# Products of the identity with itself in TensorE's idle time, in a chain of convolution, attention and spectral stages

**Profile.** One profiled execution on the slowest core, in us unless ns is written; L12 is line 12 of the kernel. 1 busy time (PEld: TensorE's weight loads), 2 busy tenths in 40 slices (PEclk: granted clock), 3 DMA queues, 4 the chain that ended last, 5 costly groups with the idle time before them and its releaser, 6 DMA issues. The chain is left out here.

```text
span 1266.8 us, 38018 instructions
## 1 busy us (share of the span) xinstructions
PE 1154.3 (91%) x16560; PEld 865.2 (68%) x16560; DVE 764.4 (60%) x1434; ACT 630.8 (50%) x1223; POOL 247.0 (19%) x260
## 2 busy tenths in 40 slices
PE   8999997999887798899879999999999999978776
PEld 5343335877676687788666778777877889866454
DVE  2994115766765577778645656565655655566672
ACT  2997763433677555445444443444344444443351
POOL 3200001760398422222231000000100000003000
PEclk9757998998999799999979999999999999999998
DMA  5910000000000012221127300000000000042002
GB/s 115 128 17 1 1 2 1 6 2 2 2 2 1 24 47 57 52 55 44 25 65 170 74 2 2 10 10 2 2 14 6 2 2 2 2 91 45 1 1 67
DMA packets 63650, 36.48 MB, mean 29 GB/s; under 512 B 31325, under 2 KB 62109, under 8 KB 63485
## 3 DMA queue, kind: packets, MB, share of 16 engines
q1 hardware_dynamic: 63101, 32.99, 12.6%
q10 hardware_dynamic: 384, 1.07, 0.3%
HBM read 22.38 MB, written 2.21 MB: 19 GB/s over the span
## 5 line engine op out<-in xcount | busy, mean ns | idle before, releaser
L1249 PE MATMUL sp_y<-hankel,sp_ut 128*64 128x256 f16 (+1 forms) x1536 | 137.6, 272 | 0.0
L1397 DVE TENSOR_TENSOR sp_sums_lo<-sp_y,sp_sums_hi 128x512 bf16<-128x512 f32 x128 | 85.2, 687 | 43.1 <-ACT sp_sums_hi L1361 42.8
L1233 PE MATMUL sp_y<-hankel_sum,sp_ut 128*64 128x512 f16 x768 | 111.1, 382 | 0.0
L1233 PE MATMUL sp_y<-hankel,sp_ut 128*64 128x512 f16 x768 | 110.9, 381 | 0.0
L1245 PE MATMUL sp_y<-hankel,sp_late 128*64 128x258 f16 (+1 forms) x1024 | 110.3, 273 | 0.0
L1249 PEld LDWEIGHTS sp_y<-hankel,sp_ut 128*64 128x64 f16 x1536 | 96.2, 109 | 0.2
L1361 ACT CAST sp_sums_hi<-sp_y 128x512 f16<-128x512 f32 x128 | 71.7, 587 | 49.2 <-PE sp_y L1249 48.3
L1370 ACT CAST sp_sums_hi<-sp_whole 128x512 f16<-128x512 f32 x64 | 42.6, 665 | 101.6 <-DVE sp_whole L1403 101.6
L1245 PEld LDWEIGHTS sp_y<-hankel,sp_late 128*64 128x64 f16 x1024 | 71.6, 109 | 27.1 <-issue 0.2
L1314 PE MATMUL sp_o<-sp_sums_hi,mix 128*64 128x128 f16 (+2 forms) x1024 | 87.8, 272 | 1.0 <-DVE sp_sums_lo L1406 1.0
L1403 DVE TENSOR_TENSOR sp_whole<-sp_y,sp_shared 128x512 f32<-128x512 f32 x64 | 44.2, 691 | 70.6 <-PE sp_y L1249 70.6
(11 more groups left out here) (386 smaller groups left out, 2790.3 us busy)
## 6 DMA issues: line engine op xcount, KB each, us to landing
hankel<-phi_rows SPq DMA_DIRECT2D x32, 160.0 KB, 3.3
hankel_sum<-phi_rows SPq DMA_DIRECT2D x32, 128.2 KB, 3.2
win_xt<-normed SPq DMA_DIRECT2D x64, 56.0 KB, 2.4
ex_w<-in_L_ffn_weight SPq DMA_DIRECT2D x1, 2080.0 KB
m_plus<-in_L_ffn_M_phi_plus SPq DMA_DIRECT2D x2, 1024.0 KB, 13.6
m_minus<-in_L_ffn_M_phi_minus SPq DMA_DIRECT2D x2, 1024.0 KB, 16.2
sp_late<-sp_ut SPq DMA_DIRECT2D x32, 64.0 KB, 2.1
out<-x SPq DMA_DIRECT2D x8, 256.0 KB, 3.8
```

What stands on the lines that cost most here:

```text
L1233: mm = nc.tensor.matmul(out[HALF[a], :, :], ut[g % 2][:, hu, b, s, a, :], table[:, hf, 2 * j:2 * j + 2, lo + 1 - a:lo + 1 - a + SPAN], sta ...
L1249: mm = nc.tensor.matmul(out[HALF[a], :, P + a:SPAN], ut[g % 2][:, hu, b, s, a, :], m.hankel[:, hf, some, CORNER:CORNER + P - a], start=Fal ...
L1397: nc.vector.tensor_tensor(summed(sums_lo, b, r), by_parity(y_ps[r]), summed(sums_hi, b, r), ALU.subtract).then_inc(y_c[r], 1)
```

**Timings so far.**

| what | value |
|---|---|
| median of 3 runs | 1270.33 us (1269.8 to 1272.96) |
| profiled execution, its own time | 1268.53 us |
| its span | 1266.8 us |
| TensorE matmul busy | 1154.3 us, 91% |
| VectorE busy | 764.4 us, 60% |
| ScalarE busy | 630.8 us, 50% |
| mean granted TensorE clock | 0.947 |

**Computes.**

```python
x = _L0_conv_ref(x, w_theta, w_phi, w_g, w_last)       # non-local attention over 1024 positions, 32 channels
x = _L1_conv_ref(x, w_d, b_d, w_u, b_u, w_r, b_r, w_l, b_l)   # four recurrent passes, one line after another:
#   new = x_line + relu(conv1d(previous_line, w, 9 taps) + b), down, up, right, left
t = _to_tokens(x)
t = t + _L2_attn_ref(_ln_t(t), Wq, Wk, Wv, Wu, bu)     # attention in a window of 32 tokens, 8 heads
t = t + _L2_ffn_ref(_ln_t(t), sigma, phi, M_u, M_phi_plus, M_phi_minus, log_weights, gumbel)  # 16 long causal filters
t = t + _L3_attn_ref(_ln_t(t), Wq, bq, Wk, bk, Wv, bv, Wo, bo)  # linear attention, 8 heads
t = t + _L3_ffn_ref(_ln_t(t), gate_w, gate_b, weight1, weight2) # 32 experts, each takes its 8 best tokens
return _from_tokens(t, x)
```

**Modification.** A helper issues a given number of matmuls whose operands are both the 128x128 float32 identity and whose result goes to a PSUM region that nobody reads at that time. It waits for nothing and signals nothing. It is called in the non-local stage (7, 2, 2, 3 and 4 products), at the start of the vertical passes (8 and 4), at the start and the end of the horizontal passes (2 and 2, and 13), behind the last three pieces of each of the four norms (2, 2 and 4, or 7 in the window norm; a PSUM bank is added for them), in window attention (3 and 11) and at the start and the end of the spectral stage (4 and 12). One wait is new: ahead of the first pair in the non-local stage TensorE waits for all but three of the row exponentials, a wait that the ones behind it already contained.

```diff
--- before.py
+++ after.py
@@ -45,6 +45,13 @@
         return nc.alloc_semaphore(name=name)
 
     return sb, pb, sem
+
+
+
+def keep_warm(nc, m, out, count):
+
+    for n in range(count):
+        nc.tensor.matmul(out, m.ident[:, :], m.ident[:, :], start=True, stop=True, skip_group_check=True)
 
 
 
@@ -192,6 +199,7 @@
                 for im in range(QUAD):
                     mm = nc.tensor.matmul(ps[3][rows_of(im), 0:C], m.w_last[:, :], m.ident[0:C, 0:C], start=True, stop=True)
                 mm.then_inc(lt_ok, 1)
+                keep_warm(nc, m, ps[0][:, 0:P], 7)
                 pe.wait_ge(wt_c, 2)
 
                 def project(q):
@@ -311,12 +319,16 @@
                 values()
                 for s in range(1, PAIRED):
                     score(s)
+                pe.wait_ge(ex_ok, ROWS - 3)
+                keep_warm(nc, m, ps[2][:, 0:P], 2)
                 pe.wait_ge(cut_ok, 1)
                 pe.wait_ge(ex_ok, ROWS - 2)
                 turn_shift(0, 0, ps[3][:, 0:BANK])
                 turn_shift(0, 1, ps[3][:, BANK:T]).then_inc(turn_ok, 1)
+                keep_warm(nc, m, ps[2][:, 0:P], 2)
                 score_t(0)
                 score_t(1)
+                keep_warm(nc, m, y_ps[:, 0:P], 3)
                 for u in range(UNITS):
                     attend(u)
                     if u + 2 < UNITS:
@@ -331,6 +343,7 @@
                         turn_scale(u // NB)
                 output(GROUPS_Y - 1, 0)
                 output(GROUPS_Y - 1, 1)
+                keep_warm(nc, m, ring[0][:, 0:P], 4)
 
             @block.scalar
             def _(act):
@@ -493,8 +506,10 @@
         with nc.Block() as block:
             @block.tensor
             def _(pe):
+                keep_warm(nc, m, conv[1], lines.warm_before)
                 if beside is not None:
                     beside.tensor_first(pe)
+                keep_warm(nc, m, conv[1], lines.warm_behind)
                 for n in range(1, FWD + BWD + 1):
                     odd = n % 2
                     pe.wait_ge(fetch_ok, n)
@@ -519,6 +534,7 @@
                     mm.then_inc(conv_ok, 1)
                     if beside is not None:
                         beside.tensor(pe, n)
+                keep_warm(nc, m, conv[(FWD + BWD + 1) % 2], lines.warm_end)
 
             @block.vector
             def _(dve):
@@ -586,6 +602,7 @@
 class RowLines:
 
     beside_conv = True
+    warm_before, warm_behind, warm_end = 8, 4, 0
 
     def __init__(self, m):
         self.grid = m.rows
@@ -607,6 +624,7 @@
 class ColumnLines:
 
     beside_conv = False
+    warm_before, warm_behind, warm_end = 2, 2, 13
 
     def __init__(self, m):
         self.rows, self.cols, self.x = m.rows, m.cols, m.x
@@ -693,6 +711,7 @@
         scaled = [sb(f"scaled{tag}{k}", [P, 2 * TP, C]) for k in range(2)] if by_token is None else None
         centred = [pb(f"centred{tag}{k}", [P, 2 * TP, C]) for k in range(AHEAD + 1)]
         back = [pb(f"back{tag}{k}", [P, BANK]) for k in range(2)]
+        warm_ps = pb(f"warm{tag}", [P, BANK])
         cen_ok, sq_ok, var_ok, dev_ok, inv_ok, scaled_ok, back_ok, out_ok = (sem(n + tag) for n in (
             "centred_ready", "square_ready", "var_ready", "dev_ready", "inv_ready", "scaled_ready", "turned_back", "normed_ready"))
         def scaled_piece(u):
@@ -720,6 +739,8 @@
                     for j in range(TP):
                         mm = nc.tensor.transpose(back[u % 2][:, j * P:(j + 1) * P], scaled_piece(u)[:, 2 * j:2 * j + 2, :].rearrange("p a c -> p (a c)"), m.ident[:, :])
                     mm.then_inc(back_ok, 1)
+                    if u >= N - AHEAD:
+                        keep_warm(nc, m, warm_ps[:, 0:P], 2 if u < N - 1 else 4 if by_token is None else 7)
 
             @block.scalar
             def _(act):
@@ -977,8 +998,10 @@
                     attend(i)
 
                 query(0)
+                keep_warm(nc, m, o_ps, 3)
                 scores(0)
                 query(1)
+                keep_warm(nc, m, o_ps, 11)
                 for i in range(CHUNKS):
                     body(i)
                 output(LAST)
@@ -1329,6 +1352,7 @@
 
                 for part in range(len(PARTS)):
                     turn(0, part)
+                keep_warm(nc, m, y_ps[3][:, 0, 0:P], 4)
                 for g in range(G):
                     for j in range(KP):
                         for later in parts_at(g, j):
@@ -1339,6 +1363,7 @@
                             autoregressive(g)
                         near_mix(g, j)
                 far_mix(G - 1, KP - 1)
+                keep_warm(nc, m, y_ps[0][:, 0, 0:P], 12)
 
             @block.scalar
             def _(act):
```

**Outcome.** Change in run time: -0.67%.

The change makes the kernel faster. Over 17 executions the median went from 1273.51 us to 1265.82 us; the ratio is 0.9933, with a 95% interval of 0.9914 to 0.9952, so about 8.5 us of 1273 (6 to 11). Single executions spread widely: 1268.7 to 1280.9 us before, 1262.8 to 1271.1 us after. The two profiled executions were 1268.53 us (before, a little shorter than the shortest of its 17) and 1267.82 us (after, in the slower half of its 17), so their spans differ by 0.8 us only. They are used to say where the time lies, not how much the whole is worth.

A forecast was written before the change was run, and what follows sets the result against it. The prediction took the kernel to be held by TensorE in the spectral stage and by cross-engine chains elsewhere. About 15 us of seam gains, taken as 11, less 1 us for products, gave net 10 us: 1260 us, range 1252 to 1267.

The forecast's parts named there:

- the mechanism: At the seams TensorE stood idle, its clock fell to 1.2 GHz and the next real work paid; products act there.
- what the clock gives: Over all seams: about 15 us if the clock stays up everywhere, taken as about 11 us.
- what the products cost: Some 112 products at 0.13 us each, 15 us nearly all in idle time; 1 us charged.
- the sum: Gains at all seams, estimated from the clocks of two-microsecond stretches: about 15 us if the clock stays up everywhere.
- 2.0 us (first transposed scores): Non-local stage, turning the shift and the first transposed scores: 2.0 us gained from a held clock.
- 2.5 us (vertical passes): Start of the vertical passes, where TensorE was full at half clock: 2.5 us gained.
- 1.8 us (horizontal passes): Start of the horizontal passes: 1.8 us gained from a held clock.
- The term for the start of window attention: Start of window attention: 3.0 us gained from a held clock.
- The window norm: Window norm, ahead of window attention: 0.8 us gained from a held clock.
- The term for the spectral start: Start of the spectral stage, where twelve hankel products took 2.77 us at half clock: 2.8 us gained.
- The last two norms and the experts: Last norms and expert stage: 2.0 us gained together from a held clock.

The follow-up runs named there:

- the early products alone: The changed kernel with only the 32 products up to the start of the horizontal passes kept; ratio 0.9962 to the kernel before, median 1271.91 us.
- All late products together: The changed kernel with only the products behind the other three norms' last pieces and the spectral stage's 4 and 12 kept; ratio 0.9985, median 1273.16 us.
- the control: The whole change with each product moving one column of the identity instead of 128, at the same places; ratio 1.0064 to the kernel before, median 1281.81 us.

**Why the prediction was right, and where it was not.**

The prediction said faster, 1260 us, a gain of 10 us from the median of three executions, 1270.33 us, in a range of 1252 to 1267 us. Measured were 1265.82 us and a ratio of 0.9933 (0.9914 to 0.9952), 8.5 us. The time came out 5.8 us above the forecast; 3.2 us of that is the starting point, since over 17 executions the kernel before took 1273.51 us. The direction and the mechanism were right. That the size is nearly right too is in part luck: both what the clock gives and what the products cost were set too low, and single terms of the sum were wrong in both directions.

**The main cause is the granted clock that the added work holds up.** The whole change with the products cut to one column, the same 448 instructions at the same places, with the same new wait and PSUM bank, took 1.0064 of the time before (1.0034 to 1.0093), where the change takes 0.9933. The difference of 0.013, some 17 us, is what the work of the products does (each of the two kernels was built once; how much one build differs from the next was not tried). In the profiled executions 84.0 us are at half clock with the change, 132.6 us before it and 139.8 us with one column; over all executions they are about 77, 119 to 125, and 137 us. That the array's clock is gated to 1.2 GHz when little is done and 2.4 GHz comes back with sustained work is what the Trainium skill, "TensorE: Matmul & The Clock Gate", Part 1, states; the traces agree (at the start of window attention and of the spectral stage the clock is 1.00 with the full products and 0.50 with one column).

**The price of the products was set too low.** The prediction took 0.13 us for one, 15 us for all, and charged 1 us of it. Its 0.13 us came from eight records in 1.06 us; a float32 product is two records, so it is four products in that time. Twelve took 2.94 us, 0.25 us each, and 112 take 27 us. At half clock it is nearly the double: eight of them took 3.76 us, and the turn of the taps behind them came 2.1 us later than before. What of this reaches the end is best seen in the kernel with one column, whose products take as long as the full ones (2.84 us for twelve) and hold no clock: it is 8 us (4 to 12) slower than before. Its clock was a little lower too (137 us at half clock, against 125 us beside it), which by the 0.14 us per us seen among executions makes about 2 us, an estimate. So the net of 8.5 us is some 17 us given back by the clock, where the prediction had 11, less a price of some 8 us, where it had 1.

**The early places gave the most.** With the products up to the horizontal passes alone the kernel took 0.9962 (0.9932 to 0.9993), 4.8 us less (1 to 9). In four traces with them the horizontal passes began at 305.0 us on average (301.3 to 308.2), in four without, or with one column, at 309.3 us (307.6 to 312.0). The prediction's terms for this part were 2.0 us (first transposed scores), 2.5 us (vertical passes) and 1.8 us (horizontal passes). The last was wrong in kind: first to last line took 95.6 us against 95.8 us, because VectorE was full there at either clock (1.93 of 2 us at 0.50, 1.97 at 1.00). The prediction had read half speed from the rows of the clock, and not what the stage waited for. The first two came true only where the clock stayed up. From the last score to the first attended block it took 8.4 us in two traces with the products and 10.0 and 10.3 us in the two others, where the clock was at half, against 9.6 to 10.0 us in the traces without them. From the last non-local output to the last line of the vertical passes it took 102.6 and 102.7 us with all products and the clock up, 105.3 us before the change, and 105.5 us in the trace of the change, where the clock was down as the products began. A gain of 1.4 to 1.7 us at the start of the non-local stage (first score at 20.6 instead of 22.0 us) was missing in the sum.

**The term for the start of window attention was met and then lost.** The window norm and the first chunks came out 1.5 and about 3 us shorter, against 0.8 and 3.0 us in the prediction. But chunk 2 to chunk 31 took 180.6 and 183.6 us in the two traces with these products and 174.6 to 180.5 us in five without them. With only these products the kernel took 1.0019 (0.9990 to 1.0049), no gain; with all others 0.9957 (0.9925 to 0.9988). In that stage TensorE stops about once in two chunks for up to 1.7 us with no data to wait for, in total 17.8 us with the change and 14.2 us before it; that is 3.6 of the 6.0 us by which the stretch was longer. With the change the clock also fell once behind such a stop, before it never. The Trainium skill, "Runtime: NRT & Kernel Launch", "Instruction fetch mechanics", says that an engine's instructions are refilled in blocks of 16 KiB and that the cost is mostly hidden; the packets of 16 KB agree, the stops of 0.4 to 2.0 us, if they are that, are not hidden. The prediction stopped at the point where the clock came back and took what was won there as won at the end. That the lead itself makes the stage longer is not shown: the trace with the early products alone, which has none of these, took 180.5 us there.

**The term for the spectral start was wrong in kind.** It was 2.8 us, from twelve matmuls at half clock (2.77 us) that became 1.46 us. The next product needs `sp_late`, whose copies land when they did before (the last one was issued at 660.4 us, against 660.1 us): TensorE waited 2.43 us for them, the clock fell behind the wait, and from the first turn to the autoregressive part the three traces with these products took 18.3 to 20.4 us, against 16.8 to 17.5 us. A wait for a DMA stood right behind, hidden by the slow clock. The last two norms and the experts, 2.0 us in the sum, gave 0.8 and 1.4 us, as forecast. All late products together are worth little: 0.9985 (0.9964 to 1.0006).

**What stays open.** Where the 8 us of the kernel with one column lie is known from one trace only, and that is its slowest execution: the attention from chunk 2 to 31 took 182.8 us (174.6 before), the linear attention 1.4 and 1.7 us more in its two parts, the last norm to the experts' first product 44.7 us instead of 41.1 us. Whether a shift of the instructions puts TensorE's stops where they cost more, or a build of a kernel has a pace of its own, was not tried. The single parts also add to less than the whole: 4.8 us gained, 2.4 us lost and 1.9 us gained are 4.3 us, against 8.5 us; the intervals (each about 2.5 to 4 us to either side) allow it, but do not settle it. And the clock's time at half speed, counted over the whole span, explains less than the control does: 42 to 48 us less of it, at 0.14 us each, is 6 to 7 us, an estimate; the count holds falls that cost nothing beside falls that cost much.

**What to carry to other kernels.**

Half clock costs time only where TensorE's work is what the next step waits for: before a stretch at half clock is counted as a gain, look whether another engine is full there, whether a DMA lands right behind, and whether the lead is still there when the next stage ends. Work that holds the clock must end before the awaited work is ready; count its real price (a float32 product is two matmuls, 0.25 us here), and at half clock nearly twice that (0.47 us). As the clock falls at other places from one execution to the next, judge such a change by many executions and their mean clocks, and by a kernel that has the same instructions without the work.

**What the runs showed of the hardware.**

- The clock of one and the same stretch differs between executions. At the end of the non-local stage, up to which the code is the same, it was 1.00 in one and 0.50 in another; 16 expert products took 3.84 us in one execution and 6.01 us in another. Executions of one kernel spread by 8 to 19 us.
- TensorE stopped in window attention about every 12 to 13 us, 0.4 to 2.0 us long, in the middle of runs of small matmuls (376 matmuls and weight loads per chunk of about 6 us, 62 per us); nothing of the kind is seen in the spectral stage, where it issues 27 per us. Behind some of the stops of 1.6 us and more the clock fell to 0.50 (one to two times in six of eight traces).
- Nearly empty matmuls are not free: twelve float32 products with the 128x128 identity took 2.84 us with one column and 2.94 us with 128, and 112 products of one column made the kernel 0.64% slower.
